# Split float32r first layers in both halves of a state-space and expert block, with in-place weight splits, sums by pairs of chunks and another order on GpSimd

**Trace summary.** One profiled execution on the slowest core, in us unless ns is written; L12 is line 12 of the kernel. 1 busy time (PEld: TensorE's weight loads), 2 busy tenths in 40 slices (PEclk: granted clock), 3 DMA queues, 4 the chain that ended last, 5 costly groups with the idle time before them and its releaser, 6 DMA issues.

```text
span 257.4 us, 3735 instructions; the slowest of 8 cores (251.4 to 257.4 us)
## 1 busy us (share of the span) xinstructions
PE 184.4 (72%) x1062; PEld 160.3 (62%) x1062; DVE 205.4 (80%) x403; ACT 156.1 (61%) x444; POOL 118.8 (46%) x129
## 2 busy tenths in 40 slices
PE   1780007007070899966999999899999988999993
PEld 1350005005050698853887878787998877999992
DVE  2566495999799894998779999999996777688664
ACT  2459689879778755456186977687544853333330
POOL 4101464839894935250378579796974200000000
PEclk9998555757568555775699999999999999999998
DMA  6208997899999924940034172330000000000000
GB/s 154 78 22 104 253 277 182 194 284 270 279 295 230 238 81 135 271 145 4 11 93 165 63 224 33 84 108 24 20 4 0 0 3 20 0 3 1 4 0 20
DMA packets 14484, 28.16 MB, mean 109 GB/s; under 512 B 3424, under 2 KB 9472, under 8 KB 14464
## 3 DMA queue, kind: packets, MB, share of 16 engines
q1 hardware_dynamic: 13424, 26.92, 38.9%
q10 hardware_dynamic: 1040, 1.01, 1.6%
HBM read 27.52 MB, written 0.41 MB: 108 GB/s over the span
## 4 chain that ended last, share of the span: by engine, by line
PE 32%; issue 21%; POOL 20%; DVE 12%; DMA 8%; ACT 3%; SPq 3%; POOLq 0%; DVEq 0%; ACTq 0%
POOL Bt L460 7%; PE y_sum L562 6%; POOL Ct L474 6%; POOL S L507 5%; DMA Ct<-bc_rows 5%; PE y_sum L614 4%; PE f L590 3%; PE e L614 3%; DVE e L986 3%; PE f L579 2%; PE f L584 2%; PE f L580 2%; SPq L376 2%; DVE f L986 1%; DMA X<-in_x 1%
## 5 line engine op out<-in xcount | busy, mean ns | idle before, releaser
L562 PE MATMUL y_sum<-Ct,y_order 128*128 128x256 f32 (+1 forms) x200 | 50.4, 414 | 50.7 <-DVE Ct L996 50.6
L767 ACT ACTIVATE e<-CC,absA 128x128 f32<-128x128 f32 x217 | 65.6, 354 | 22.4 <-DVE Ct L996 19.3
L562 PEld LDWEIGHTS y_sum<-Ct,y_order 128*128 128x128 f32 x200 | 40.6, 253 | 57.2 <-DVE Ct L996 31.9
L986 DVE TENSOR_TENSOR_SCAN e<-DD,e 128x774 f32<-128x774 f32 (+1 forms) x34 | 63.6, 1871 | 0.3
L474 POOL TENSOR_TENSOR Ct<-Ct,IV 128x384 f32<-128x384 f32 (+1 forms) x40 | 42.1, 1055 | 32.1 <-ACT IV L783 32.1
L460 POOL TENSOR_TENSOR Bt<-Bt,U 128x384 f32<-128x384 f32 (+1 forms) x39 | 41.1, 1056 | 20.9 <-DMA Bt<-bc_rows 20.9
L590 PE MATMUL f<-h2T,WE 128*128 128x256 f32 x144 | 40.8, 409 | 0.0
L840 ACT ACTIVATE S<-f,WE 128x256 f32<-128x256 f32 x36 | 15.0, 470 | 24.3 <-PE f L584 24.3
L590 PEld LDWEIGHTS f<-h2T,WE 128*128 128x128 f32 x144 | 27.0, 208 | 2.5
L614 PE MATMUL y_sum<-WE,HID 128*128 128x128 f32 x208 | 27.7, 276 | 0.2 <-DVE HID L1082 0.2
L614 PEld LDWEIGHTS y_sum<-WE,HID 128*128 128x128 f32 x208 | 26.4, 192 | 1.4 <-issue 0.4
(11 more groups left out here) (191 smaller groups left out, 302.7 us busy)
## 6 DMA issues: line engine op xcount, KB each, us to landing
WE<-in_wexp SPq DMA_DIRECT2D x18, 386.0 KB, 9.7
Bt<-bc_rows SPq DMA_DIRECT2D x5, 768.0 KB, 6.2
Ct<-bc_rows SPq DMA_DIRECT2D x5, 768.0 KB, 7.3
Bt<-bc_rows SPq DMA_DIRECT2D x4, 896.0 KB, 10.2
Ct<-bc_rows SPq DMA_DIRECT2D x4, 896.0 KB, 11.3
GR<-gate_rows SPq DMA_DIRECT2D x12, 128.0 KB, 3.4
Bt<-bc_rows SPq DMA_DIRECT2D x2, 384.0 KB, 8.8
Ct<-bc_rows SPq DMA_DIRECT2D x2, 384.0 KB, 10.9
```

Source lines behind the costliest of these rows:

```text
L562: last = mm(YSA[:, cols], y_order[:, :], Ct[step % CRING][:, j * TB + cols.start:j * TB + cols.stop], start=first and j == 0, stop=False, ...
L767: last = A(eb(i)[:, j * SEG + 1:(j + 1) * SEG].rearrange("p (t w) -> p t w", w=2), c, ACT.Exp, scale=absA[:, n0 + j:n0 + j + 1])
L986: own(V.tensor_tensor_scan(e, DD[i % 2][:, 0:n * SEG], e, 0.0, ALU.subtract, ALU.min))
```

**Starting point.**

| what | before |
|---|---|
| median of 3 runs | 257.6 us (255.72 to 258.9) |
| profiled execution, own time | 259.25 us |
| its span, slowest core | 257.4 us |
| TensorE (PE) busy | 184.4 us, 72% |
| VectorE (DVE) busy | 205.4 us, 80% |
| ScalarE (ACT) busy | 156.1 us, 61% |
| GpSimd (POOL) busy | 118.8 us, 46% |
| chain that ended last | PE 32%, issue 21%, POOL 20%, DVE 12%, DMA 8% |

**Task.**

```python
h = _layernorm(x) * (1 + ca) + sa
x = x + ga * _L0_attn_ref(h, ...)       # a selective scan: 512 tokens, 128 channels, 32 states
h = _layernorm(x) * (1 + cb) + sb
x = x + gb * _L0_ffn_ref(h, ...)        # 16 routed experts (top 2) and a shared one
...
def step(state, inp):                   # in _L0_attn_ref
    A_bar = exp(dt_t[:, :, None] * A[None])
    B_bar = dt_t[:, :, None] * B_t[:, None, :]
    state = clip(state * A_bar + B_bar * x_t[:, :, None], -10.0, 10.0)
    y = einsum('bn,bdn->bd', C_t, state)
...
for e in range(16):                     # in _L0_ffn_ref
    h = silu(xf @ W1[e] + b1[e]) * (xf @ W11[e] + b11[e])
    y = y + (h @ W2[e] + b2[e]) * gates[:, e, None]
z = silu(xf @ Ws1 + bs1) * (xf @ Ws11 + bs11) @ Ws2 + bs2
```

**Modification.** First layers of both halves use the three float32r products. The low parts overwrite the weights in place; the high parts of nine matrices have homes of their own, and those of the others lie over tiles that are used early only. All splits run during the scans, high parts on ScalarE and low parts on GpSimd, five in the first half and one in each of the first 13 units of the second. The sums over states go by two chunks (128 columns), the last step's second pair by single chunks. GpSimd forms B rows times inputs of the next unit ahead of the C product of this one. The first step's rows and inverses come whole and no longer in parts. One h2T tile serves both halves, and part of the second half's routing (mid4b) moves behind the first expert.

```diff
 def sums(u):
     step, k = divmod(u, KC)
-    out = []
-    if k == 0 and step and step % NG == 0:
-        out += [("ysum_last", u - 1)]
-    elif k and step % NG == NG - 1:
-        out += [("ysum_part", u - 1)]
-    if step % NG:
-        out += [("ysum", (step - 1, j)) for j in share(SIZES[(step - 1) % NG], k)]
-    return out
+    if k < 2 and (step == 0 or step % NG == 0):
+        return [("ysum", (step - 1, range(SIZES[-1]), 3, 4))] if step and k == 0 else []
+    of = step - 1 if k < 2 else step
+    n = SIZES[of % NG]
+    out = [("ysum", (of, range(n // 2) if k % 2 == 0 else range(n // 2, n), 2 - k // 2 * 2, 4 - k // 2 * 2))]
+    return out + [("ysum", (of, range(n), 2, 3))] * (k == 3 and step % NG == NG - 1)
...
+        if u == 1:
+            out += [("ub", 2), ("ub", 3)]
+        elif u != 2 and u + 1 < NU:
+            out += [("ub", u + 1)]
         if u > 1:
             out += [("prod", 0 if u == 2 else u - 1), ("wc", u)]
         out += sums(u)
...
-        if u + 1 < NU and u != 2:
-            out += [("ub", u + 1)]
         if u == 1:
-            out += [("ub", 3), ("wc", 0), ("wc", 1)]
+            out += [("wc", 0), ("wc", 1)]
...
-        beside = {0: [("inv0", 0), ("inv0", 1), ("inv0", 2)], ...
+        beside = {0: [("inv", (0, j)) for j in range(SIZES[0])] + [("inv", (1, j)) for j in range(AHEAD)], ...
+        if u % 2 == 0 and 0 <= u // 2 - 5 < SPLIT0:
+            beside = beside + [("hi", u // 2 - 5), ("lo", u // 2 - 5)]
...
+        if SPLIT0 + v < NE:
+            weights = weights + [("hi", SPLIT0 + v), ("lo", SPLIT0 + v)]
...
-            for part in range(2):
-                first_rows(0, Bt[0], part).then_inc(b_loaded[0] if part else s("b_first"), 16)
-                first_rows(N, Ct[0], part).then_inc(c_loaded[0] if part else s("c_first"), 16)
-            for i in range(1, BRING):
+            for i in range(BRING):
                 rows(i, 0, Bt[i]).then_inc(b_loaded[i], 16)
                 rows(i, N, Ct[i]).then_inc(c_loaded[i], 16)
...
             def first_layer(dst, x, c0):
+                pe.wait_ge(s("lo_ready"), e + 1)
                 if b == 0:
-                    pe.wait_ge(w_loaded[e], 16)
...
+                    for m in range(MH):
+                        mm(to[m], brows[1 if c0 else 0][0:KB, :], bsel[0:KB, e * MH + m:e * MH + m + 1].broadcast_to([KB, TB]),
+                           start=m == 0, stop=False, skip_group_check=True)
+                for m in range(MH):
+                    mm(to[m], W1H[e][:, part[m]], h2H[:, :], start=b > 0 and m == 0, stop=False, skip_group_check=True)
+                    mm(to[m], W1L[e][:, part[m]], h2H[:, :], start=False, stop=False, skip_group_check=True)
+                if e == 0 and c0 == 0:
+                    pe.wait_ge(s("h2L_ready"), b + 1)
                 for m in range(MH):
-                    last = mm(to[m], W[e][:, part[m]], h2T[b][:, :], start=False, stop=m == MH - 1, skip_group_check=True)
+                    last = mm(to[m], W1H[e][:, part[m]], h2L[:, :], start=False, stop=m == MH - 1, skip_group_check=True)
                 return last
...
-                elif what == "lo" and i < DEDICATED:
+                elif what == "lo":
                     pool.wait_ge(s("hi_ready"), i + 1)
+                    gp.tensor_tensor(W1L[i], W[i][:, 0:2 * H], W1H[i].bitcast(F32), ALU.subtract).then_inc(s("lo_ready"), 1)
```

More of the change, by code:

```diff
@@ L54 @@
 EARLY_W = 0
-DEDICATED, LOWS = 4, [0, 0, 0, 1, 3]
+AHEAD = 3
+OWN_HOME, SPLIT0 = 9, 5
 NBIAS, LOW = NE * MH, 64
@@ L125, in unit @@
             n = SIZES[(step + 1) % NG]
-            out += [("inv", (step + 1, j)) for j in (share(n, k) if step else range(n * max(k - 1, 0) // (KC - 1), n * k // (KC - 1)))]
+            out += [("inv", (step + 1, j))
+                    for j in (share(n, k) if step else range(AHEAD + (n - AHEAD) * max(k - 1, 0) // (KC - 1) * (k > 0),
+                                                             AHEAD + (n - AHEAD) * k // (KC - 1)))]
         out += [("scan", u)]
@@ L145, in second_half @@
         out += [("second", x)] + [("acc_from", 1)] * (x == NE + SHARED) + [("acc", x - 1)] * (x > NE + SHARED)
-        return out + [("lo", DEDICATED + LOWS[-1] + x - NE)] * (x - NE < NE - DEDICATED - LOWS[-1])
+        return out
     items = [("exp", 0), ("ub", 0), ("steps", 1), ("exp", 1), ("ratios", 0)]
@@ L150, in schedule @@
     for u in range(HALF):
-        beside = {0: [("inv0", 0), ("inv0", 1), ("inv0", 2)], 4: [("store_rows", 1), ("load_bias", 0)], 6: [("soft", 1)],
+        beside = {0: [("inv", (0, j)) for j in range(SIZES[0])] + [("inv", (1, j)) for j in range(AHEAD)], 4: [("store_rows", 1), ("load_bias", 0)], 6: [("soft", 1)],
                   7: [("sums", 1)], 8: [("mods", 0)], 9: [("guards", 0)], 10: [("bias", 0)], 12: [("brows", 0)],
@@ L159, in schedule @@
              ([("warm", 6), ("mid1", 0)], [("mid2", 0), ("warm", 6)]),
-             ([("mid3", 0), ("logits", 0), ("h1", 0), ("h1", 1)], [("mid4", 0), ("act1", 0), ("act1", 1)]),
+             ([("mid3", 0), ("logits", 0), ("h1", 0), ("h1", 1)], [("low_h2", 0), ("mid4", 0), ("mid4b", 0), ("act1", 0), ("act1", 1)]),
              ([("mid5", 0), ("gate_t", 0)], [("h11", 0)] + q(0) + q(1) + h1(2) + h1(3) + [("gate_rows", 0)])]
-    x, split = 0, 0
+    x = 0
     for u in range(HALF, NU):
@@ L169, in schedule @@
         else:
[L170 to L174, removed]
+            items += unit(u, weights, x, last=u == NU - 1)
             x += 1
-    items += [("prod", NU - 1), ("ysum_last", NU - 1), ("gate_y", 1), ("res", 1)]
+    items += [("prod", NU - 1)] + sums(NU) + [("gate_y", 1), ("res", 1)]
     rest = [[("hid", y)] + [("h11", y + 1)] * (y + 1 < NE) + [("second", y)] for y in range(x, NE)]
@@ L184, in schedule @@
                 items += [("warm", 6)]
-        if j < 3:
-            items += [("hi", e) for e in range(DEDICATED + 5 * j, min(DEDICATED + 5 * j + 5, NE))]
-        items += [("lo", e) for e in range(DEDICATED + LOWS[j], DEDICATED + LOWS[j + 1])]
         if j == 3:
@@ L191, in schedule @@
         items += r
-    items += [("h1", NE), ("logits", 1), ("h1", NE + 1), ("h11", NE), ("h11", NE + 1), ("mid4", 1), ("act1", NE), ("act1", NE + 1), ("mid5", 1)]
+    items += [("h1", NE), ("logits", 1), ("h1", NE + 1), ("h11", NE), ("h11", NE + 1), ("mid4", 1), ("act1", NE), ("act1", NE + 1)]
+    after = {NE: [("mid4b", 1)], NE + 1: [("mid5", 1), ("fin", 0)]}
     for y in range(NE, NB * NE):
-        items += second_half(y) + [("fin", 0)] * (y == NE + 1)
+        items += second_half(y) + after.get(y, [])
     items += [("acc", NB * NE - 1), ("fin", 1)]
@@ L223, in col @@
             return cs[rows, at["cols"][0] + i:at["cols"][0] + i + 1]
-        wmod_sb, b2_sb = sb("wmod_sb", 6 * D), sb("b2_sb", D, F32, E)
-        Wall = sb("WE", NE * WE)
-        W = [Wall[:, k * WE:(k + 1) * WE] for k in range(NE)]
+        b2_sb = sb("b2_sb", D, F32, E)
         bias_sb = sb("bias_sb", NE * 2 * MH)
@@ L234, in build @@
         SA, CA, SB, CB, SAB = (mc[:, i:i + 1] for i in range(5))
-        gab, sgn, mag = sb("gab", 2 * D), sb("sgn", 2 * D), sb("mag", 2 * D)
+        gab = sb("gab", 2 * D)
         gg, gbias = sb("gg", D), sb("gbias", D)
@@ L238, in build @@
         st, mv, ve, rstd, mexp = sb("st", 6 * TT), sb("mv", 2 * TT), sb("ve", TT), sb("rstd", TT), sb("mexp", TT)
[L239 to L242, removed]
+        hbT, ZG = sb("hbT", T), sb("ZG", T)
+        CC, U = sb("CC", T), sb("U", T)
         kap = sb("kap", NB * KC)
         bcb = sb("bcb", 1)
-        BC = sb("BC", T, F32, 2 * N)
         absA, negA = sb("absA", N), sb("negA", N)
@@ L251, in build @@
         om, X2n = sb("om", TB), sb("X2n", TB)
-        h2T = [sb(f"h2T{b}", TB) for b in range(NB)]
+        h2T = sb("h2T", TB)
         lg, pick1, pick2, rp, ex, gt = (sb(n, BT * E) for n in ("lg", "pick1", "pick2", "rp", "ex", "gt"))
@@ L262, in build, with once @@
         h2H, h2L = sb("h2H", TB, F32R), sb("h2L", TB, F32R)
[L263 to L271, removed]
+        Bt, Ct, IV = ([sb(f"{name}{i}", GM * TB) for i in range(count)]
+                      for name, count in (("Bt", BRING), ("Ct", CRING), ("IV", IRING)))
+        W1H = [sb(f"W1H{e}", 2 * H, F32R) for e in range(OWN_HOME)]
+        with ExitStack() as early:
+            def once(name, cols, parts=P):
+                return early.enter_context(nc.sbuf_tensor(name, [parts, cols], F32))
+            Wall = once("WE", NE * WE)
+            W = [Wall[:, k * WE:(k + 1) * WE] for k in range(NE)]
+            wmod_sb, sgn, mag = once("wmod_sb", 6 * D), once("sgn", 2 * D), once("mag", 2 * D)
+            Xn, hT, XC = once("Xn", T), once("hT", T), once("XC", T + KW - 1)
+            XS, DT, C0, BC = once("XS", T), once("DT", T), once("C0", T), once("BC", T, 2 * N)
+        Wlow = sb("WL", NE * WE, F32R)
+        W1L = [Wlow[:, e * WE:e * WE + 2 * H] for e in range(NE)]
+        W1H = [t[:, :] for t in W1H + [sb(f"W1H{e}", 2 * H, F32R) for e in range(OWN_HOME, NE)]]
```

(88 more changed lines are left out.)

**Estimate beforehand.** The prediction took VectorE to set the pace where the change acts, with gains only from its idle time elsewhere. Its terms, 3 + 3 + 1.5 + 1 - 1.5 = 7 us saved, gave 250.5 us, range 244 to 257.5.

**After the run.** The kernel now needs 2.8% more time.

| what | before | after |
|---|---|---|
| median of 4 runs | 257.26 us (255.72 to 258.9) | 264.24 us (263.41 to 266.27) |
| ratio (95% interval) | | 1.0282 (1.0195 to 1.0369) |
| span of the profiled execution, slowest core | 257.4 us | 262.3 us |
| VectorE busy | 205.4 us | 205.1 us |
| GpSimd busy | 118.8 us | 136.1 us |

The interval leaves no doubt that the kernel is slower; whether by more than 2% it leaves just open.

A forecast was written before the change was run, and what follows sets the result against it.

The forecast's parts named there:

- the charge on GpSimd: Second half: fourteen more low halves at 1.28 us, one a unit, about 1.2 us free a unit; charged 1.5 us.
- The other side: GpSimd fills, VectorE waits 1 us in each of ten units, start gains lost: 264 us; slower by over 2%: 0.11.
- The start: First rows of B and C come whole, two quick transfers for four slow ones, later tiles in sooner: 3 us gained.
- The turn of the halves: Between halves: sums by pairs of chunks gain 3 us; float32r first layers gain 0.3 us on each of five, 1.5 us.
- The end: Last experts, TensorE busy 20.00 of 20 us: taking the splits away there gives perhaps 1 us, before that loop begins.

**Why the prediction was wrong.**

**The main cause.** Thirteen low parts of 1.28 us, one in each of the first 13 units of the second half, fill GpSimd. With only 64 of the 512 columns of each formed, the ratio to the kernel before fell from 1.0282 to 0.9898, some 9.9 us. Some 6.0 us of that is one starved VectorE instruction on each core: the seed that opens a step of the scan, a product of six or seven columns with both inputs in SBUF, took 4.7 to 5.1 us where it had taken 0.17. With that seed made a copy with one input in SBUF and GpSimd's work unchanged, the ratio was 1.0049. And in the kernel before, 14 idle subtractions on GpSimd without a gap, with nothing of the change, gave every core such a seed of 3.9 to 5.1 us and a ratio of 1.0336. The rest is mostly VectorE waiting for C products: with the copy in place, it waited 3.3 us for them on the slowest core.

**The step that failed** was the charge on GpSimd: 14 more low parts, one a unit, in a stretch with about 1.2 us free a unit, for 1.5 us. The price was right (1277 ns) and the free time nearly (from 140 to 160 us 4.93 us are free, 1.1 us a unit); the conclusion was not. From one low part to the next GpSimd took, without a gap, from 127.30 to 131.95 us, 4.65 us a unit, and VectorE needs 4.47 us (before, scans start at 146.51 and 150.98 us). So a part longer than the free time made GpSimd the pace, 0.2 us a unit. More than that, the charge held no term for what GpSimd without a gap does to another engine, and that was the larger part: a VectorE product of 0.17 us took 5.11 us on the slowest core. The low parts cost some 9.9 us against 1.5.

**The other side**, as the prediction told it, had the very time, 264 us, and the right engine, GpSimd full from the sixth to the thirteenth unit of the second half. Its route was 1 us of waiting for products in each of ten units. Those waits are there, but are 0.2 to 0.7 us each; most of the loss came in one instruction that it did not name. That the time agrees is partly luck.

**The start**, credited with 3 us for whole tiles of rows in place of halves, gave 4.6 us by the eighth unit, and only partly for that reason. The first whole tiles took 8.0 us (B) and 11.6 us (C) to land, about as long as the halves (8.8 and 10.9 us) and not the 6.2 us that whole tiles took before, at the median. VectorE's waits for the first products still fell, from 5.49 to 3.92 us on the slowest cores. About as much came from the order on GpSimd, which had no credit. In the kernel before, VectorE waited in the sixth unit for a B product, since GpSimd did a C product first that had to wait for ScalarE's inverses:

```profile
41.84 1.13 POOL L474 TENSOR_TENSOR Ct<-Ct,IV 128x448 f32<-128x448 f32 x1 [5.49 <-ACT IV L783]
44.17 0.62 DVE L980 TENSOR_TENSOR DD<-f,Bt 128x448 f32<-128x448 f32 x1 [2.48 <-POOL Bt L460]
```

On all eight cores this wait was 2.48 to 2.49 us before; the change has none, and with the old order on GpSimd put back alone it was there again, 1.51 to 1.52 us. About 2.4 us of the lead went back at the fifteenth unit, where VectorE waited 0.97 us for a B product and 1.47 us for a C product; on GpSimd a low part stood before them, which had waited 1.95 us for ScalarE's rounding, and ahead of the C product also a sum of 1.27 us (XG) that the kernel before does behind it. The five splits of the first half were counted among the fourteen, but nothing was charged for what they do there. That they cause most of this is read from the traces and wasn't isolated.

**The turn of the halves**, where the sums over states were credited with 3 us and the first layers in float32r with 1.5 us, was right in kind. VectorE's wait for the sums fell from 3.20 to 0.57 us (the timelines of before and after; the wait stands last):

```profile
101.83 0.42 DVE L1011 SCALAR_TENSOR_TENSOR yg<-y_sum,ZG 128x256 f32<-128x256 f32 x1 [3.20 <-PE y_sum L562]
```

```profile
97.28 0.42 DVE L984 SCALAR_TENSOR_TENSOR yg<-y_sum,ZG 128x256 f32<-128x256 f32 x1 [0.57 <-PE y_sum L549]
```

Six float32r products at half clock take 1.28 us, from 118.71 to 119.99 us, where 1.4 was estimated and four float32 ones took 1.71 (TensorE's timeline after):

```profile
118.71 0.42 PE L564 MATMUL f<-h2H,W1H 128*128 128x256 f32 x1
...
119.99 0.63 PE L561 MATMUL f<-bsel,brows 100*128 100x256 f32 x2
```

The lead was 1.9 us before the turn, 4.5 us in it and 3.7 us at the eighth unit behind, so turn and layers kept 1.8 us of the 4.5 credited. Another 1.0 us went into two waits for C products behind low parts (0.70 and 0.30 us): with the low parts cut short, which has no such waits, the lead grew by 2.8 us over the same units.

**The end**, credited with 1 us for taking the splits out of it, cost 1.3 us: on the slowest core the last scan starts 3.6 us later than before, and the span is 4.9 us longer. On this core the granted clock was 0.81 in the nine microseconds behind the last scan, against 1.00 before; ahead of it TensorE had been busier before (19.86 of 20 us from 180 to 200 us, and 16.35 after). The windows of after and of before:

```profile
198.00:207.00 9.00, 8.11 (x54) 7.94 (x55) 5.12 (x18) 0.00 (x0) 0.70 (x1) 0.81 0.01 2
```

```profile
194.00:203.00 9.00, 8.86 (x64) 7.88 (x64) 6.25 (x20) 6.10 (x12) 3.07 (x4) 1.00 0.00 0
```

Four of the eight cores show this, and from the start of the last scan to the end they took 65.9 to 66.1 us. The other four took 64.5 to 64.6 us, as all eight did before: their clock stayed at 1.00, though TensorE had been as little busy there (16.39 of 20 us on core 2). The last sums took 2.04 us on the slowest core and 1.55 us on core 2. So nothing was won at the end even at full clock; why the clock fell on four cores only stays open.

Even with the thirteen low parts of the second half cut short, then, the change is worth 1.0% (0.9898), 2.6 us, and not the 8.5 us credited: VectorE sets the pace, and about half of the lead won in the first half went back at the fifteenth unit.

**What to carry to other kernels.**

Work moved onto an engine that is off the critical path is priced against that engine's free time in each unit of the stretch, with the longest operation, not against its share of the span. Where GpSimd is to run without a gap, look for VectorE operations with two inputs in SBUF, however small, and give them one input in PSUM or do their product earlier: here the seeds with one input in PSUM and the copied seed took at most 0.17 us. When an engine's busy time stays and its count of instructions in a window falls, look for one long instruction: its end, laid beside the other engines' timelines, tells what held it.

**What the runs showed of the hardware.**

A VectorE product of 128x7 with both inputs in SBUF took 0.17 us in the kernel before and 5.11 us beside GpSimd operations that read SBUF (with the old order on GpSimd up to 5.5 us), and it ended 0.03 us after one of them. VectorE's scans, with one input in PSUM, kept their time beside the same load (63.6 us for 34 before and after). By the Trainium skill (SBUF — State Buffer, SBUF: two separate sides), a VectorE instruction with two SBUF inputs and a GpSimd instruction that reads SBUF share a lock: the one that starts first has it for its whole instruction, and the other is blocked. The trace agrees that it is blocked; but here it stayed blocked past the end of one GpSimd operation and through three or four more, until none followed at once (on one core, with the old order on GpSimd, through one more only, 2.15 us).

It did not always: at many ends of a GpSimd operation the seed got through though the next operation began at once. Where another operation stood right behind, this went by the length of GpSimd's run without a gap, the operation under way counted. In the changed kernel the seed was never held past the operation under way after 8 or 9 operations, in four of seven cases after 12, and always after 16 or 28. The traces of all the kernels with such a seed agree: none of 84 such seeds was held after up to 11 operations, 16 of 28 after 12 or 13, and all 16 after 16 or more. This is a count and not an experiment: run length wasn't varied by itself, and what decides it at a given boundary stays open. So does whether a short pause on GpSimd would have set the seed free.
